# Key masks copied in 4 KB runs, the group mask moved to GpSimd, and the first max pass one unit later

**Trace summary.** How to read it: one execution, slowest core, us unless ns; L and a number is a source line. 1 busy time by engine, 2 the same in 40 slices (tenths; PEclk the granted TensorE clock), 3 DMA queues, 4 the chain that set the end, 5 groups by cost and what they waited for, 6 DMA issues and landing times.

```text
span 141.7 us, 4338 instructions; the slowest of 8 cores (140.0 to 142.0 us)
## 1 busy us (share of the span) xinstructions
PE 130.7 (92%) x1744; PEld 98.4 (69%) x1744; DVE 95.8 (68%) x217; ACT 90.9 (64%) x168; POOL 85.8 (61%) x112
## 2 busy tenths in 40 slices
PE   5999987499979999998989999999999998999990
PEld 5988854488757767674767777777776674777770
DVE  4887989965969986456556455577986547437351
ACT  7798755069946535659848797614536458887840
POOL 7867689800898696595764730843745833666630
PEclk9999999658999999999999999999999999999999
DMA  4999994888999810130003672900200000000003
GB/s 106 205 225 217 236 322 134 206 181 149 199 289 249 279 44 0 15 110 0 5 9 116 153 161 65 238 11 5 56 5 0 0 14 5 0 5 5 0 0 148
DMA packets 20848, 14.76 MB, mean 104 GB/s; under 512 B 6751, under 2 KB 18910, under 8 KB 20830
## 3 DMA queue, kind: packets, MB, share of 16 engines
q1 hardware_dynamic: 19822, 11.95, 36.5%
q10 hardware_dynamic: 1008, 2.56, 6.7%
HBM read 9.27 MB, written 3.77 MB: 92 GB/s over the span
## 4 chain that ended last, share of the span: by engine, by line
PE 72%; DVE 6%; DMA 6%; ACT 4%; issue 3%; POOL 3%; SPq 3%; POOLq 0%; ACTq 0%; DVEq 0%
PE pR L686 11%; PE pR L688 10%; PE pR L687 10%; PE pO L686 7%; PE pR L873 6%; PE pC L793 6%; DMA w_raw<-w_experts 6%; PE pO L687 5%; PE pO L688 5%; PE pF L850 5%; PE pF L756 5%; SPq L431 3%; PE pF L736 2%; DVE GR L1219 2%; POOL maskb L618 2%
## 5 line engine op out<-in xcount | busy, mean ns | idle before, releaser
L590 POOL TENSOR_TENSOR HL<-HID,HH 128x512 fp32r<-128x512 f32 x34 | 43.9, 1291 | 36.7 <-ACT HH L1072 36.7
L1064 ACT ACTIVATE SG<-pR 128x512 f32<-128x512 f32 x34 | 20.2, 597 | 34.2 <-PE pR L688 34.1
L686 PE MATMUL pR<-xh,gu_hi 128*128 128x512 f32 x68 | 30.6, 449 | 3.4 <-DVE HID L1268 2.9
L1268 DVE TENSOR_TENSOR HID<-pR,SG 128x512 f32<-128x512 f32 x34 | 23.4, 689 | 10.8 <-PE pR L688 9.4
L1278 DVE TENSOR_TENSOR HID<-HID,pC 128x512 f32<-128x512 f32 x32 | 21.9, 684 | 12.1 <-PE pC L793 12.1
L688 PE MATMUL pR<-xh,gu_lo 128*128 128x512 f32 x68 | 27.5, 405 | 0.0
L687 PE MATMUL pR<-xl,gu_hi 128*128 128x512 f32 x68 | 27.5, 404 | 0.0
L1072 ACT ACTIVATE HH<-HID 128x512 fp32r<-128x512 f32 x34 | 21.4, 628 | 0.0
L1080 ACT ACTIVATE PT<-pF 128x512 f32<-128x512 f32 x32 | 17.6, 597 | 5.4 <-PE pF L850 5.3
L1257 DVE TENSOR_REDUCE NM<-pF 128x5 f32<-128x480 f32 (+1 forms) x26 | 15.8, 644 | 5.3 <-PE pF L756 5.3
L686 PEld LDWEIGHTS pR<-xh,gu_hi 128*128 128x128 f32 x68 | 13.3, 196 | 7.9 <-issue 4.0
(11 more groups left out here) (131 smaller groups left out, 191.1 us busy)
## 6 DMA issues: line engine op xcount, KB each, us to landing
w_raw<-w_experts ACTq DMA_DIRECT2D x6, 384.0 KB, 4.6
QS<-q_dram SPq DMA_DIRECT2D x4, 384.0 KB, 6.7
KS<-k_dram SPq DMA_DIRECT2D x4, 384.0 KB, 8.2
KS<-k_dram SPq DMA_DIRECT2D x4, 288.0 KB, 8.7
k_dram<-KP SPq DMA_DIRECT2D x4, 256.0 KB, 6.4
w_raw<-w_experts SPq DMA_DIRECT2D x2, 384.0 KB, 7.4
KS<-maskb SPq DMA_DIRECT2D x2, 384.0 KB, 6.1
q_dram<-QP SPq DMA_DIRECT2D x2, 384.0 KB, 7.2
```

Source lines behind the costliest of these rows:

```text
L590: pool.tensor_tensor(HL[:, n % HH_SLOTS, :], HID[:, n % HID_SLOTS, :], HH[:, n % HH_SLOTS, :].bitcast(f32), ALU.subtract).then_inc(s_hl, 1)
L686: nc.tensor.matmul(dst, hi, m_hi, start=start, stop=False)
L1064: nc.scalar.activation(silu_at(n), gate_bank(n)[:, :], ACT.Silu).then_inc(s_sg, 1)
L1268: v.tensor_tensor(HID[:, n % HID_SLOTS, :], up_bank(n)[:, :], silu_at(n), ALU.mult).then_inc(s_h1, 1)
```

**Timings so far.**

| what | before |
|---|---|
| median of 3 runs | 143.74 us (143.26 to 143.91) |
| profiled execution, its own time | 144.65 us |
| span of the page's core | 141.7 us (the 8 cores: 140.0 to 142.0) |
| PE busy | 130.7 us, 92% of the span |
| DVE busy | 95.8 us, 68% |
| ACT busy | 90.9 us, 64% |
| POOL busy | 85.8 us, 61% |
| DMA packets | 20,848, of them 6,751 under 512 B and 18,910 under 2 KB; 14.76 MB |

**Task.**

```python
def _L0_attn_ref(x, Wq, Wk, Wv, Wo, last_k_init, last_v_init):   # 16 heads of 8, window of 64 keys
    ...
    q = (x @ Wq.T).reshape(b, l, h, dh)
    k = (x @ Wk.T).reshape(b, l, h, dh)
    v = (x @ Wv.T).reshape(b, l, h, dh)
    ...
    idx = jnp.arange(l)[:, None] + jnp.arange(w)[None, :]
    k_win = k_pad[:, idx]
    v_win = v_pad[:, idx]
    scores = jnp.einsum('blhd,blwhd->blwh', q, k_win) * dh ** (-0.5)
    attn = jax.nn.softmax(scores, axis=2)
    out = jnp.einsum('blwh,blwhd->blhd', attn, v_win).reshape(b, l, d)
    return out @ Wo.T

def _L0_ffn_ref(...):                                            # 32 experts in 8 groups, 8 taken of 4 groups
    scores = jax.nn.sigmoid(logits)
    sc = scores + gate_bias
    grp = sc.reshape(-1, G, E // G)
    group_scores = jax.lax.top_k(grp, 2)[0].sum(-1)
    gidx = jax.lax.top_k(group_scores, TKG)[1]
    gmask = jnp.sum(jax.nn.one_hot(gidx, G, dtype=sc.dtype), axis=1)
    smask = jnp.repeat(gmask, E // G, axis=1)
    masked = jnp.where(smask > 0, sc, jnp.zeros_like(sc))
    tki = jax.lax.top_k(masked, TOPK)[1]
    ...
    g = jax.nn.silu(jnp.einsum('th,eih->tei', h, w_gate))
    u = jnp.einsum('th,eih->tei', h, w_up)
    routed = jnp.einsum('tei,ehi->th', g * u * combine[:, :, None], w_down)
    sg = jax.nn.silu(h @ sh_gate.T)
    shared = sg * (h @ sh_up.T) @ sh_down.T
    return (routed + shared).reshape(B, S, Hd)

xn = _layernorm(x, axis=-1)                                      # x: 32 x 256 x 128
x = x + _L0_attn_ref(xn, ...) + _L0_ffn_ref(xn, ...)
```

**Patch.** The four fills of the even masks read from the first four heads of the odd half of `KS` instead of from `maskb`: with both sequences of four heads one run is 4 KB in place of 512 bytes. ScalarE fills those four heads (both sequences, 2048 columns) ahead of the conversion of the projection weights, in place of eight heads of one sequence behind it, and VectorE fills the other odd masks. The DMA of the second weight chunk goes ahead of the mask copies, the third is issued in unit 2 in place of unit 0. The three steps of the group mask go from VectorE (unit 2) to GpSimd, between its clearing of three and of five of the value tiles; VectorE has no routing step in unit 2. The first max pass runs in units 10 to 15 with 3, 2, 2, 2, 2, 2 fills in place of units 9 to 15 with two each. The splitting of block 1's query and key parts, the values of block 0 and one weight conversion come a unit later, and ScalarE copies the values of one sequence in two units.

```diff
--- before.py
+++ after.py
@@ -65,9 +65,9 @@
 
 
     ATT_AT = {19: 0, 33: 1}
-    PARTS_AT = 7
+    PARTS_AT = 8
     COMBINE_AT = 6
-    HIGH_AT = {0: 1, 4: 2, 9: 3, 13: 4, 17: 5, 21: 6, 25: 7, 28: 8}
+    HIGH_AT = {0: 1, 5: 2, 9: 3, 13: 4, 17: 5, 21: 6, 25: 7, 28: 8}
     FIRST_WEIGHTED = 10
     PACE = ((1, 1), (1, 0, 1), (2,))
     BURST_WEIGHTED = 8
@@ -116,16 +116,17 @@
 
 
 
-    V_AT = {5: (0, 0), 6: (0, 1), 20: (1, 0), 21: (1, 1)}
+    V_AT = {6: (0, 0), 7: (0, 1), 20: (1, 0), 21: (1, 1)}
     ROWS_AT = {10: [("c", 0)], 17: [("m", 0)], 31: [("m", 1)]}
-    MAX_FROM = {9: 0, 22: 1}
-    MAX_STEP = 2
+    MAX_FROM = {10: 0, 22: 1}
+    MAX_STEPS = ((3, 2, 2, 2, 2, 2), (2, 2, 2, 2, 2, 2, 1))
     QB = 32
     KEYS = WIN + QB
     MAX_HEADS = 512 // KEYS
     MAX_FILLS = -(-NT * H // MAX_HEADS)
-    MAX_AT = {n + i: (b, MAX_STEP * i, min(MAX_STEP * (i + 1), MAX_FILLS))
-              for n, b in MAX_FROM.items() for i in range(-(-MAX_FILLS // MAX_STEP))}
+    MAX_AT = {n + i: (b, sum(MAX_STEPS[b][:i]), sum(MAX_STEPS[b][:i + 1]))
+              for n, b in MAX_FROM.items() for i in range(len(MAX_STEPS[b]))}
+    assert all(sum(steps) == MAX_FILLS for steps in MAX_STEPS)
     beside = {n: [] for n in range(UNITS)}
     for n in range(UNITS):
         if n in ROWS_AT:
@@ -253,6 +254,7 @@
         s_identb = sem("identity_bf16_done")
         s_qfill = sem("query_stack_filled")
         s_rowq = sem("query_row_steps")
+        s_kfirst = sem("first_key_masks_stored")
         s_kmask = [sem(f"odd_key_masks{s}_stored") for s in range(SEQ)]
         s_kmd = sem("even_key_masks_stored")
         s_kiz = sem("key_init_cleared")
@@ -285,6 +287,8 @@
         s_nm = sem("max_parts_done")
         s_mr = sem("max_rows_stacked")
         s_rg = sem("route_group_steps")
+        s_rt = sem("route_groups_taken")
+        s_rm = sem("route_mask_steps")
         s_rw = sem("route_weights_done")
         s_cw = sem("combine_weight_parts")
         s_sel = sem("selection_done")
@@ -307,7 +311,8 @@
         s_dve = sem("dve_chain")
 
         NSTK = (3, 4)
-        KEY_FILLS = (3, 2)
+        RUN_HEADS = 4
+        KEY_FILLS = (3, 1)
         NPST = sum(len(rows) for rows in Q_ROWS + K_ROWS)
         HALF = HG * DH // 2
 
@@ -428,9 +433,9 @@
 
                 for rows in (slice(1, ODD_END, 2), slice(ODD_END, P)):
                     n = len(range(rows.start, rows.stop, rows.step or 1))
-                    sp.dma_start(KS[rows, 0, h0:h1, :, :].rearrange("p h s r -> p (h s) r"),
-                                 maskb[rows, :].rearrange("p (a r) -> p a r", a=1)
-                                 .broadcast_to([n, (h1 - h0) * SEQ, L])).then_inc(s_kmd, 16)
+                    sp.dma_start(KS[rows, 0, h0:h1, :, :].rearrange("p (a h) s r -> p a (h s r)", h=RUN_HEADS),
+                                 KS[rows, 1, 0:RUN_HEADS, :, :].rearrange("p (a h) s r -> p a (h s r)", a=1)
+                                 .broadcast_to([n, (h1 - h0) // RUN_HEADS, RUN_HEADS * SEQ * L])).then_inc(s_kmd, 16)
 
             def load_stacks(b, s):
 
@@ -469,10 +474,11 @@
             sp.dma_start(VI[1:WIN, :], v_init.rearrange("w h d -> w (h d)")).then_inc(s_vinit, 16)
             sp.dma_start(bias[:, :], gate_bias.rearrange("(a e) -> a e", a=1).broadcast_to([P, E])).then_inc(s_bias, 16)
 
-            sp.wait_ge(s_mask, 6)
+            load_weights(1)
+
+            sp.wait_ge(s_kfirst, 1)
             fill_even_masks(0, H // 2)
             fill_even_masks(H // 2, H)
-            load_weights(1)
             store_parts(0, 0)
 
             sp.wait_ge(s_ki, 4)
@@ -485,6 +491,7 @@
             sp.wait_ge(s_kid, 16 * len(sum(K_ROWS, ())))
             for s in range(SEQ):
                 sp.wait_ge(s_kmask[s], KEY_FILLS[s])
+                sp.wait_ge(s_kmd, 64)
                 load_stacks(0, s)
             store_parts(1, *range(NPART))
 
@@ -547,6 +554,18 @@
                 for i, x, y in ((slice(0, 2), slice(0, 2), slice(2, 4)), (2, 0, 1), (3, 2, 3), (4, 0, 3), (5, 1, 2)):
                     pool.tensor_tensor(pairs[:, :, i], four[:, :, x], four[:, :, y], ALU.add).then_inc(s_rg, 1)
 
+            def route_group_mask():
+
+                pool.wait_ge(s_rt, 1)
+                pool.tensor_scalar(GR[:, :, 0:NGRP], GR[:, :, 0:NGRP], TAKEN, None, ALU.is_equal).then_inc(s_rm, 1)
+                pool.wait_ge(s_rm, 1)
+                pool.tensor_tensor(MS[:, :, :].rearrange("p t (g a) -> p t g a", g=NGRP),
+                                   SB_[:, :, :].rearrange("p t (g a) -> p t g a", g=NGRP),
+                                   GR[:, :, 0:NGRP].rearrange("p t (g a) -> p t g a", a=1)
+                                   .broadcast_to([P, NTA, NGRP, E // NGRP]), ALU.mult).then_inc(s_rm, 1)
+                pool.wait_ge(s_rm, 2)
+                pool.tensor_scalar(flat(MS), flat(MS), 0.0, None, ALU.add).then_inc(s_rm, 1)
+
             def selection():
 
                 diagonal = [ident[0:3 * E, a * E:(a + 1) * E] for a in range(3)]
@@ -638,9 +657,11 @@
             weights_low(0)
             key_init_parts()
 
-            def values_cleared():
-                for u in range(SEQ * NQ):
+            def clear_values(u0, u1):
+                for u in range(u0, u1):
                     pool.memset(V[:, u, :], 0.0).then_inc(s_vz, 1)
+
+            def values_ones():
                 pool.wait_ge(s_vz, SEQ * NQ)
                 for i in range(HG):
                     d0 = (i * DH + HALF) % (2 * HALF)
@@ -656,7 +677,10 @@
                 if n in HIGH_AT:
                     weights_low(HIGH_AT[n])
                 if n == 0:
-                    values_cleared()
+                    clear_values(0, 3)
+                    route_group_mask()
+                    clear_values(3, SEQ * NQ)
+                    values_ones()
                 if n == COMBINE_AT:
                     route_parts()
                     selection()
@@ -1003,28 +1027,30 @@
                 act.wait_ge(*filled("r", 0))
                 nc.scalar.activation(flat(SC), before_bank["r", 0][:, 0:NTA * E], ACT.Sigmoid).then_inc(s_br, 1)
 
-            def values(b, s):
-
-                if b == 0:
+            def values(b, s, half):
+
+                if b == 0 and half == 0:
                     act.wait_ge(s_vz, SEQ * NQ)
                     act.wait_ge(s_viz, 1)
                     act.wait_ge(s_vinit, 16)
                     diag = (V[0:WIN, s * NQ, :].rearrange("p (i x) -> p i x", x=V_STEP)[:, :, 0:P]
                             .rearrange("p i (g y) -> p i g y", y=HG * DH)[:, :, :, 0:DH])
                     nc.scalar.activation(diag, VI.rearrange("p (g i d) -> p i g d", g=NG, i=HG), copy)
-                else:
+                elif b > 0:
                     act.wait_ge(s_pv, NU * b)
 
                 act.wait_ge(*ready("v", b, s))
                 src = front("v", b, s)
                 earlier, later, whole = slice(0, WIN), slice(WIN, P), slice(0, P)
-                for w, rows, c, tokens in ((0, later, 0, earlier), (1, whole, 0, whole), (2, earlier, 0, later),
-                                           (2, later, 1, earlier), (3, whole, 1, whole)):
+                halves = (((0, later, 0, earlier), (1, whole, 0, whole)),
+                          ((2, earlier, 0, later), (2, later, 1, earlier), (3, whole, 1, whole)))
+                for w, rows, c, tokens in halves[half]:
                     diag = (V[rows, s * NQ + w, :].rearrange("p (i x) -> p i x", x=V_STEP)[:, :, 0:P]
                             .rearrange("p i (g y) -> p i g y", y=HG * DH)[:, :, :, 0:DH])
                     last = nc.scalar.activation(diag, src[tokens, c * P:(c + 1) * P]
                                                 .rearrange("p (g i d) -> p i g d", g=NG, i=HG), copy)
-                last.then_inc(used("v", b, s)[0], 1)
+                if half == 1:
+                    last.then_inc(used("v", b, s)[0], 1)
 
             def max_rows(b):
 
@@ -1048,12 +1074,12 @@
                                      row_q[:, :].rearrange("p (a q) -> p a q", a=1)
                                      .broadcast_to([P, (h1 - h0) * NT * 2, WIN]), copy).then_inc(s_qfill, 1)
 
-            def fill_odd_masks(s, h0, h1):
+            def fill_first_masks():
 
                 act.wait_ge(s_mask, 6)
-                nc.scalar.activation(KS[:, 1, h0:h1, s, :],
+                nc.scalar.activation(KS[:, 1, 0:RUN_HEADS, :, :].rearrange("p h s r -> p (h s) r"),
                                      maskb[:, :].rearrange("p (a r) -> p a r", a=1)
-                                     .broadcast_to([P, h1 - h0, L]), copy).then_inc(s_kmask[s], 1)
+                                     .broadcast_to([P, RUN_HEADS * SEQ, L]), copy).then_inc(s_kfirst, 1)
 
             def silu(n):
 
@@ -1083,9 +1109,9 @@
             act.wait_ge(s_kiz, 1)
             nc.scalar.activation(first[:, :], ki[:, 0:1], ACT.Sigmoid)
             fill_queries(0, H // 2)
+            fill_first_masks()
```

(33 more changed lines are left out.)

**After the run.** Change in run time: +3.1%.

The changed kernel takes 148.31 us (147.11 to 150.98) against 143.5 us (142.73 to 143.91) for the kernel before: ratio 1.031, 95% interval 1.023 to 1.040. It is 4.8 us slower where 4 us less was forecast. Its profiled execution took 150.98 us, the slowest of the four; one core of it spans 147.3 us, the other seven 142.2 to 145.0. The ratios in this document leave out slow executions such as this one, and the medians keep them. I read cores 0 and 7 (143.4 and 143.1 us); the wait in unit 22, on which the argument rests, is the same on all eight.

A forecast was written before the change was run, and what follows sets the result against it. TensorE bounds the kernel, held up before the first max pass by VectorE, then DMA. The later sets the gain: 36.9 + 1.4 - 33 = 5.3 us on core 7, nearer 4 elsewhere; 4 off 143.7 was given as 139.8 us, range 137.8 to 142.2.

The forecast's parts named there:

- the sum: Expert loop start to first max pass: VectorE, then DMA, hold TensorE up; removing both takes 4 us off 143.7 us.
- after that it is nearly always busy: From the first max pass on, TensorE was taken as nearly always busy, with time lost earlier not won back.
- VectorE holds TensorE up in unit 2: Unit 2: the group mask costs VectorE 3.0 us while TensorE's next banks wait for the product behind it.
- GpSimd can take the group mask over: Unit 2's mask moves to GpSimd, said to have slack there, its result wanted only at unit 3.
- 4.9 us: TensorE reaches the first scores earlier by this much: some 2.5 us of idle time and most of 2.4 us of clock.
- the 1.4 us of unit 9: Work of unit 9 done ahead of the first scores as they move to unit 10, counted as gain.
- the 2.8 us idle between 20 and 28 us: TensorE busy 5.23 of 8 us around unit 2's group mask; some 2.5 us of the idle time was to go.
- stores and stacks come 3 to 4 us earlier: DMA ahead of the first scores: last store packets at 23.4 us, first key stacks from 36.9 to about 33 us.
- The mask copies in 4 KB runs: Ahead of stores and key stacks: copies in 4 KB runs should take less of the queues than in 512-byte runs.
- The later of the two sets the gain: First scores wait for TensorE or the key stacks, whichever is later: 5.3 us gained on core 7, nearer 4 elsewhere.
- The risk that I named: Third weight chunk keeps stacks at 36.9 us or later; TensorE idles about 4 us at unit 10; 144.6 us; slower: 0.07.

**Why the prediction was wrong.**

- The main cause of the measured outcome was not in the sum at all. The sum ended with the first max pass and took the rest of the kernel as it was ("after that it is nearly always busy"). But the change also copies block 1's values in two units each, so that unit 20's copy ends in unit 21 and unit 21's in unit 22. The second half of unit 21's copy then stands on ScalarE behind a cast, a weight conversion and the silu of unit 22, and TensorE's second group of scores in unit 22 needs the bank that it frees. TensorE waits 2.5 us there on every core, and on core 0 its granted clock is 0.83 over the 10 us around it, 1.7 us more. With this part alone added to the kernel before, the kernel took 148.45 us (ratio 1.035); with it alone undone in the changed kernel, 144.14 us (1.002). I had read the diff of that function as a move of block 0's work and left it out; in a stretch in which TensorE never waits, this new wait was paid in full.
- That VectorE holds TensorE up in unit 2, and that GpSimd can take the group mask over, held. TensorE's wait of 1.9 to 2.6 us behind it is at most 0.2 us after, and the clock between 28 and 34 us on core 7 is 1.00 instead of 0.72. The size was too large: 4.9 us was forecast, and on core 7 TensorE is ready for its first scores at 33.9 us with the 1.4 us of unit 9 done, before at 35.6 us without them: 35.6 - 33.9 + 1.4 = 3.1 us (2.4 to 4.3 us on the eight cores). Part of the reason is that 0.8 of the 2.8 us idle between 20 and 28 us is an earlier wait, at 21 us, which stayed. Nor did GpSimd have slack there, as I had written: it was busy 7.93 of the 8 us. VectorE waited 0.9 us for the mask at 24 us, and TensorE did not have to.
- That stores and stacks come 3 to 4 us earlier, the stacks at about 33 us, failed, and with it the forecast gain. On core 7 the last store was issued at 21.6 instead of 19.9 us and landed at 25.8 instead of 23.4 us, and the first scores, which directly follow the stacks there, started at 35.6 us, 1.5 us earlier than before. In all runs with the new mask copies these are issued at 7.8 instead of 5.9 us, when ScalarE has made the first fill (5.92 to 7.81 us on core 7); and the third weight chunk, at 19.4 instead of 15.3 us, now runs beside the last stores. With that chunk put back in unit 0, the loads were issued 1 us earlier and nothing else came of it (144.06 us). What else in the change holds the stacks back is open.
- I had read the wait for the stacks on core 7, and before the change it was the only core that waited for the first ones. On the other seven TensorE itself came last. Without VectorE's hold TensorE waited on all of them: with only the mask moved the kernel took 143.78 us (0.999), and TensorE stood idle for 0.8 to 2.9 us before its first scores, on at least four cores for the stacks.
- The mask copies in 4 KB runs were to take less of the queues than in 512-byte runs. They did not gain much: from issue to landing the large ones take 4.8 to 5.1 us on the eight cores in place of 5.3 to 6.1 us, beside other transfers in each case. The Trainium skill, "DMA: Bandwidth & Descriptors", section "Why small descriptors are slow (HBM only)", says that transfers from SBUF to SBUF do not pay the penalty of small descriptors; a gain of some 0.7 us is small, as one would expect by it, though the other traffic at that time also changed. The main queue does have a little less to do: on core 7 its packets took 36.4% of 142.0 us before and 34.6% of 143.1 us after, 51.7 and 49.5 us.
- "The later of the two sets the gain" was right, and it is why the mask's move is worth nothing by itself. There was a third wait that I had not counted: with the scores in unit 10, their second fill needs the bank that ScalarE empties of the combine weights, and on six of eight cores of the kernel with block 1's values whole it could not start before 37.0 us. The later start still helps: with the pass from unit 9 again, that kernel took 145.98 us.
- The risk that I named had the third weight chunk keep the stacks at 36.9 us or later, TensorE idle and its clock low at unit 10, and about 144.6 us. The wait and the clock are there: on core 7 the clock is 0.75 from 36 to 40 us. The reason is not: putting the chunk back changed nothing. So the changed kernel without the split, at 144.14 us, comes near that number partly by luck, and the changed kernel as it is, at 148.31 us, is far from it.
- A slip: 143.7 less 4 is 139.7, not 139.8 us.

**What to carry to other kernels.**

Read every reordering of a diff as a change of who holds a shared bank and for how long, and check it for every block and unit that it touches: a copy cut in two frees its bank only with the second half, after all that its engine does between. A stretch without idle time on the bottleneck has no slack, so a reordering of a side engine there is free or costs its full wait, here 2.5 us and, where the clock fell behind it, 1.7 us more. Where several things end at about the same time, as VectorE's hold and the stack loads here, removing one can show nothing; time them apart, on every core, before a sum is made.

**What the runs showed of the hardware.**

The 128x64 compare of the group mask took 2.12 to 2.64 us on VectorE on all eight cores of the kernel before, and 0.38 to 0.40 us on GpSimd in the kernel after. The size of the operation does not explain it: the last step of the same mask, on 128x256, took VectorE 0.48 us. GpSimd was clearing the value tiles beside the compare, in eight memsets without a gap. Its timeline on core 7:

```profile
20.79 4.00 POOL L643 MEMSET V<- 128x544 f32 x8
24.84 1.21 POOL L647 MEMSET V<- 128x256 f32 x4
```

The compare started at 22.71 us and ended at 24.84 us, 0.05 us after the eight. On every core it ended 0.04 to 0.06 us after them, also on core 3, where it started half a microsecond earlier against them and took 2.64 us. The tensor_tensor product of VectorE just ahead of it, from PSUM and SBUF, took its usual 0.69 us under the same memsets. The Trainium skill, "SBUF — State Buffer", section "Who interferes with whom", says that VectorE's tensor_scalar can take a mode that needs the ports shared with GpSimd, and that whichever comes second is then fully blocked; the ends on eight cores agree with it. Not every tensor_scalar waits so long: the 128x256 one ran from 25.33 to 25.81 us beside the four smaller memsets, one of which took 0.45 us in place of 0.31. If 0.48 us is taken as the most that the compare costs by itself, at least 1.6 us (2.13 - 0.48) of the 3.0 us that the move took from VectorE was this block, and not work. That is an estimate; a run with the memsets elsewhere was not made.

The penalty behind a wait varies from core to core. The same 2.5 us wait in unit 22, with TensorE busy before and after it, was followed by a granted clock of 0.83 over 86 to 96 us on core 0 and 1.00 on core 7 of one execution, so that the stretch from unit 20 to unit 24 grew by 4.2 us on one and 2.7 us on the other. On core 0 it is 0.50 of full speed, the level of 1.2 GHz, from 91 to 93 us, where a 128x512 matmul takes 0.63 us in place of 0.40. In the kernel before with the split alone it is the other way round: 1.00 on core 0 and 0.83 on core 7.
